# A transformer block with two expert layers: the gate and the residual ride with the gathered row in both layers

### Which function is being tuned?

```python
# x: (4, 1024, 256) float32; 8 experts, hidden width 512; 16 heads of 16
def _L0_ffn_ref(x, Wr, br, W1, b1, W2, b2):
    tokens = x.reshape(-1, d)
    probs = jax.nn.softmax(tokens @ Wr + br, axis=-1)
    expert = jnp.argmax(probs, axis=-1)
    max_prob = jnp.take_along_axis(probs, expert[:, None], axis=-1)
    h = jax.nn.relu(jnp.einsum('td,edh->teh', tokens, W1) + b1[None])
    y = jnp.einsum('teh,ehd->ted', h, W2) + b2[None]
    out = jnp.take_along_axis(y, expert[:, None, None], axis=1)[:, 0, :]
    return (out * max_prob).reshape(x.shape)

x = x + 0.5 * ffn(layernorm(x), ...)
x = x + attn(layernorm(x), ...)          # causal, 16 heads
x = x + 0.5 * ffn(layernorm(x), ...)     # the same weights
```

### What was edited?

The table in DRAM that rows are gathered from gets 513 columns in place of 512: normalized row, residual, gate. Both routing stages write the normalized rows and x into it, and then the gate, a column of 4096 single floats at a pitch of 2052 bytes, on the sync engine's queue; the stage ends after these have landed. In layer 0 that adds the store of x (4 MB) to the routing stage and the residual to each gathered row. The expert stage of both layers has eight row buffers, which lie in x's own place in SBUF, and forms finished rows from y, the gathered gate and the gathered residual. The projection loads finished rows straight into x, all four sequences one behind the other, and no longer multiplies and adds. The three gate parts, their marks, their 32 matmuls and the sums behind them leave layer 1's plan.

```diff
+GATE = 2 * D
+BOTH = GATE + 1
+X_RING = 8
@@ route: sync engine
-                    rows = k.xn_rows if first else k.both_rows[:, :, 0:D]
-                    sp.dma_start(rows[bass.ds(b * SEQ_BLOCKS + h * HB, HB), :, :].rearrange("i p d -> p i d"),
+                    sp.dma_start(k.both_rows[:, :, 0:D][bass.ds(b * SEQ_BLOCKS + h * HB, HB), :, :].rearrange("i p d -> p i d"),
@@
+                sp.wait_ge(k.x_rest_in, 16)
+                for b in range(B):
+                    store_x(sp, k, b)
@@
+            sp.wait_ge(gate_made, 1)
+            sp.dma_start(k.both_rows[:, :, GATE:GATE + 1].rearrange("i p a -> p (i a)"),
+                         k.gate[:], allow_slow_non_contiguous=True).then_inc(gate_stored, 16)
+            sp.wait_ge(gate_stored, 16)
+            sp.wait_ge(k.x_stored, 16 * B * (layer + 1))
+            if not first:
                 sp.wait_ge(rest_in, 16 * 2 * E)
-                sp.wait_ge(k.x_stored, 16 * B)
@@ route: vector engine
-            if not first:
-                ordered(nc.vector.tensor_copy(gate_part[0][:], k.gate[:]))
-                ordered(nc.vector.tensor_tensor(gate_left[:], k.gate[:], gate_part[0][:], ALU.subtract))
-                ordered(nc.vector.tensor_copy(gate_part[1][:], gate_left[:]))
-                ordered(nc.vector.tensor_tensor(gate_part[2][:], gate_left[:], gate_part[1][:], ALU.subtract))
+            dve.sem_inc(gate_made, 1)
@@
-            if not first:
-                for n in range(3):
-                    nc.vector.tensor_tensor(at_gate[:, :, n, :], at_block[:, :, 0, :],
-                                            gate_part[n][:].unsqueeze(2).broadcast_to([P, BLOCKS, SLOT_BLOCKS]),
-                                            ALU.mult)
@@
-            if not first:
-                ordered(nc.vector.tensor_copy(k.slot_gate[:], slots_ps[:, 3, :]))
-                for n in (4, 5):
-                    ordered(nc.vector.tensor_tensor(k.slot_gate[:], k.slot_gate[:], slots_ps[:, n, :], ALU.add))
@@ route: tensor engine
-                if not first:
-                    last = nc.tensor.matmul(slots_ps[:, MARKS:, :], at_row[:, j, :], at_gate[:, j, :, :],
-                                            start=False, stop=(j == BLOCKS - 1), skip_group_check=True)
@@ experts
-        RING = 2 * AHEAD if last_stage else AHEAD
-        if last_stage:
-            x_rows = [k.x[:, 2 * u:2 * u + 2, :].rearrange("p a d -> p (a d)") for u in range(RING)]
-        else:
-            x_rows = [sb(f"x_rows{u}", [P, D]) for u in range(RING)]
+        RING = X_RING
+        x_rows = [k.x[:, 4 * u:4 * u + 4, :].rearrange("p a d -> p (a d)")[:, 0:BOTH] for u in range(RING)]
@@ experts: gpsimd
-                    pool.wait_ge(y_copied if last_stage else x_turned, j - (RING - 1))
+                    pool.wait_ge(y_copied, j - (RING - 1))
@@
-                    out=x_rows[u][:, :], out_offset=None, in_=k.both_tok if last_stage else k.xn_tok,
+                    out=x_rows[u][:, :], out_offset=None, in_=k.both_tok,
@@
-                        out=k.y_tok, out_offset=where, in_=y_rows[u][:], in_offset=None).then_inc(y_out[u], 16)
+                    out=k.out_tok if last_stage else k.x1_tok, out_offset=where, in_=y_rows[u][:], in_offset=None,
+                    bounds_check=N_TOK - 1, oob_is_err=False).then_inc(y_out[u], 16)
@@ experts: vector engine
-                if not last_stage:
-                    if not isinstance(j, int) or j >= Y_RING:
-                        dve.wait_ge(y_out[n % Y_RING], 16 * times)
-                    nc.vector.tensor_tensor(y_rows[n % Y_RING][:], y_ps[u][:], bias, ALU.add).then_inc(y_copied, 1)
-                    return
@@
-                nc.vector.scalar_tensor_tensor(y_rows[n % Y_RING][:], y_part[:], k.slot_gate[:, bass.ds(j, 1)],
+                nc.vector.scalar_tensor_tensor(y_rows[n % Y_RING][:], y_part[:], x_rows[n % RING][:, GATE:GATE + 1],
                                                x_rows[n % RING][:, D:2 * D], ALU.mult, ALU.add).then_inc(y_copied, 1)
@@ project: sync engine
-                sp.dma_start(y[:], k.y_rows[bass.ds(b * SEQ_BLOCKS, SEQ_BLOCKS), :, :]
-                             .rearrange("i p d -> p i d")).then_inc(y_in, 16)
+            def load_x1(b):
+                rows = slice(b * SEQ_BLOCKS, (b + 1) * SEQ_BLOCKS)
+                sp.dma_start(k.x[:, rows, :], k.x1_rows[rows, :, :].rearrange("i p d -> p i d")).then_inc(x1_in[b], 16)
@@
-            load_y(1)
+            for b in range(1, B):
+                load_x1(b)
@@ project: vector engine
-                for j in blocks:
-                    nc.vector.scalar_tensor_tensor(
-                        row(b, j), y[:, j, :],
-                        k.gate[:, bass.ds(b * SEQ_BLOCKS + j, 1)], row(b, j), ALU.mult, ALU.add).then_inc(dve_step, 1)
-                dve.wait_ge(dve_step, b * LN_STEPS + (blocks[-1] + 2))
@@ common
-    k.both_tok = nc.dram_tensor("both_tok", (N_TOK, 2 * D), F32).ap()
+    k.both_tok = nc.dram_tensor("both_tok", (N_TOK, BOTH), F32).ap()
```

More of the change, by code:

```diff
@@ L176, in route @@
         unused = sb("unused", [P, SLOT_BLOCKS])
-        gate_left = sb("gate_left", [P, BLOCKS])
-        gate_part = [sb(f"gate_part{n}", [P, BLOCKS], BF16) for n in range(3)]
         slot_f = sb("slot_f", [P, SLOT_BLOCKS])
@@ L194, in route @@
         else:
[L195 to L198, removed]
+            at_block = xn_all[:, 0:SEQ_BLOCKS, :].rearrange("p j d -> p (j d)").bitcast(BF16)[
+                :, 0:BLOCKS * MARKS * SLOT_BLOCKS].rearrange("p (i m s) -> p i m s", m=MARKS, s=SLOT_BLOCKS)
         def xn(b, blocks):
@@ L217, in route @@
         count_ps = ps("count_ps", [P, 2, E, BLOCKS])
-        slots_ps = ps("slots_ps", [P, 2 * MARKS, SLOT_BLOCKS])
+        slots_ps = ps("slots_ps", [P, MARKS, SLOT_BLOCKS])
         b1_ps = ps("b1_ps", [P, E * KH])
@@ L244, in route @@
         rest_in = None if first else sem("rest_in")
+        gate_made = sem("gate_made")
+        gate_stored = sem("gate_stored")
         rounded = sem("rounded") if first else None
@@ L596, in _ @@
                 last = nc.tensor.matmul(slots_ps[:, 0:MARKS, :], at_row[:, j, :], at_block[:, j, :, :],
-                                        start=(j == 0), stop=(j == BLOCKS - 1), skip_group_check=not first)
-                if not first:
-                    last = nc.tensor.matmul(slots_ps[:, MARKS:, :], at_row[:, j, :], at_gate[:, j, :, :],
-                                            start=False, stop=(j == BLOCKS - 1), skip_group_check=True)
+                                        start=(j == 0), stop=(j == BLOCKS - 1))
             last.then_inc(slots_made, 1)
@@ L607, in mixture @@
         k.w2_rest = ctx.enter_context(nc.sbuf_tensor(f"w2_rest_{layer}", [P, E * KH, D], F32R))
-        k.slot_gate = ctx.enter_context(nc.sbuf_tensor(f"slot_gate_{layer}", [P, SLOT_BLOCKS], F32))
         route(nc, k, layer)
@@ L649, in experts @@
         b2_in = sem("b2_in")
-        x_in = [sem(f"slot_x_in{u}") for u in range(RING)]
+        x_in = k.slot_x_in
+        ARRIVED = [layer * 16 * len(range(u, SLOT_BLOCKS, RING)) for u in range(RING)]
         x_turned = sem("x_turned")
@@ L662, in experts @@
         y_copied = sem("y_copied")
-        y_biased = sem("y_biased") if last_stage else None
+        y_biased = sem("y_biased")
         y_out = [sem(f"y_out{u}") for u in range(Y_RING)]
@@ L670, in _ @@
         def _(sp):
-            sp.wait_ge(x_in[AHEAD - 1], 16)
+            sp.wait_ge(x_in[AHEAD - 1], ARRIVED[AHEAD - 1] + 16)
             sp.dma_start(b2[:], k.b2_dram).then_inc(b2_in, 16)
@@ L696, in send @@
                 where = bass.IndirectOffsetOnAxis(ap=k.slot_out[:, j:j + 1], axis=0)
[L697 to L702, removed]
-                        out=k.y_tok, out_offset=where, in_=y_rows[u][:], in_offset=None).then_inc(y_out[u], 16)
+                nc.gpsimd.indirect_dma_start(
+                    out=k.out_tok if last_stage else k.x1_tok, out_offset=where, in_=y_rows[u][:], in_offset=None,
+                    bounds_check=N_TOK - 1, oob_is_err=False).then_inc(y_out[u], 16)
             for j in range(RING):
@@ L846, in turn_x @@
             def turn_x(j, u, times):
-                pe.wait_ge(x_in[u], 16 * times)
+                pe.wait_ge(x_in[u], 16 * times + ARRIVED[u])
                 if not isinstance(j, int) or j > 0:
@@ L877, in down_high @@
                 if not isinstance(j, int) or j > 1:
-                    pe.wait_ge(y_biased if last_stage else y_copied, j - 1)
+                    pe.wait_ge(y_biased, j - 1)
                 passes = [(h_high[u][:, c, :], w[:, bass.ds(e * KH + c, 1), :],
@@ L995, in project @@
         PAIRS = SEQ_BLOCKS // 2
-        y = sb("p_y", [P, SEQ_BLOCKS, D])
         stats = sb("p_stats", [P, SEQ_BLOCKS, 6])
@@ L1027, in project @@
         w_split = sem("p_w_split")
-        y_in = sem("p_y_in")
+        x1_in = [sem(f"p_x1_in{b}") for b in range(B)]
         dve_step = sem("p_dve_step")
@@ L1051, in project @@
```

(40 more changed lines are left out.)

### What did one profiled run look like?

One profiled execution on the slowest core, in us unless ns is written; L12 is line 12 of the kernel. 1 busy time (PEld: TensorE's weight loads), 2 busy tenths in 40 slices (PEclk: granted clock), 3 DMA queues, 4 the chain that ended last, 5 costly groups with the idle time before them and its releaser, 6 DMA issues. The chain is left out here.

```text
span 1130.5 us, 21573 instructions
## 1 busy us (share of the span) xinstructions
PE 943.0 (83%) x6191; PEld 570.5 (50%) x6192; DVE 843.5 (75%) x2181; ACT 569.0 (50%) x993; POOL 367.1 (32%) x529
## 2 busy tenths in 40 slices
PE   4516999945888499999999999999999872599995
PEld 2305888944765233334433344334433341589995
DVE  6794677737999678886888678887885087588885
ACT  3522444423554346665666666665667731144442
POOL 1753455532442112222122112222122201255552
PEclk9657999986999799999999999999999986799998
DMA  8726522213794795454255456543110067333330
GB/s 298 224 73 228 215 75 73 73 47 101 256 302 186 186 149 77 76 77 57 42 111 73 61 75 114 77 77 50 28 57 21 1 221 263 112 106 111 103 102 17
DMA packets 86242, 129.95 MB, mean 115 GB/s; under 512 B 11245, under 2 KB 53263, under 8 KB 85904
## 3 DMA queue, kind: packets, MB, share of 16 engines
q1 hardware_dynamic: 76592, 104.24, 37.5%
q0 software_dynamic: 8736, 24.66, 7.0%
q10 hardware_dynamic: 832, 0.02, 0.0%
HBM read 77.24 MB, written 52.17 MB: 114 GB/s over the span
## 5 line engine op out<-in xcount | busy, mean ns | idle before, releaser
L1562 ACT ACTIVATE p_v<-s_ps 128x1024 f32<-128x1024 f32 (+3 forms) x384 | 300.7, 815 | 163.2 <-PE s_ps L1712 161.2
L974 DVE TENSOR_REDUCE top_scores<-side 128x1 f32<-128x512 f32 (+2 forms) x330 | 211.2, 681 | 52.9 <-PE side L964 31.1
L959 PE MATMUL side<-k,q 96*128 96x512 bf16 (+2 forms) x720 | 207.8, 332 | 10.4 <-DMA k<-k_parts 7.7
L1712 PE MATMUL s_ps<-q,k 99*128 99x512 bf16 (+3 forms) x768 | 189.6, 329 | 10.0 <-DMA q<-top_rows 5.5
L1695 PE MATMUL sum_ps<-p_v,v 128*32 128x512 f32 (+3 forms) x1536 | 165.5, 503 | 2.0 <-POOL p_v L1514 1.9
L1606 DVE CUSTOM_DVE_ANT_0 side<-side,wide_mask 128x384 f32<-128x384 f32 (+1 forms) x240 | 145.1, 643 | 29.0 <-PE side L959 28.9
L1514 POOL TENSOR_SCALAR_AFFINE_SELECT p_v<-p_v 128x256 f32<-128x256 f32 x256 | 102.5, 406 | 187.2 <-ACT p_v L1562 186.1
L959 PEld LDWEIGHTS side<-k,q 96*128 96x128 bf16 x720 | 61.9, 97 | 167.6 <-issue 81.7
L733 ACT CAST h_high<-h_cols 128x256 fp32r<-128x256 f32 x156 | 63.5, 407 | 129.3 <-DVE h_cols L799 121.3
L799 DVE TENSOR_SCALAR h_cols<-h_cols_ps,b_t 128x128 f32<-128x128 f32 x312 | 87.9, 344 | 34.5 <-PE h_cols_ps L868 34.2
L1712 PEld LDWEIGHTS s_ps<-q,k 99*128 99x128 bf16 x768 | 71.8, 99 | 70.8 <-ACT p_v L1562 21.1
(11 more groups left out here) (211 smaller groups left out, 1739.3 us busy)
## 6 DMA issues: line engine op xcount, KB each, us to landing
q<-q_parts SPq DMA_DIRECT2D x96, 128.0 KB, 4.6
k<-k_parts SPq DMA_DIRECT2D x96, 128.0 KB, 7.3
raw<-in_L_ffn_W_dram SPq DMA_DIRECT2D x32, 256.0 KB, 3.1
w_rest_saved<-w_rest SPq DMA_DIRECT2D x16, 512.0 KB, 13.5
v_rows<-p_v SPq DMA_DIRECT2D x16, 512.0 KB, 8.0
v<-v_rows SPq DMA_DIRECT2D x16, 512.0 KB, 9.1
w_rest<-w_rest_saved SPq DMA_DIRECT2D x16, 512.0 KB, 5.7
q_parts<-p_parts SPq DMA_DIRECT2D x8, 768.0 KB, 3.5
```

Of the source, the lines that this page charges most:

```text
L959: last = nc.tensor.matmul(bank[:, m * keys:(m + 1) * keys], q[0:LANES, hd, i * P:(i + 1) * P], kk[0:LANES, hd, h * HALF:h * HALF + keys], ...
L974: return nc.vector.reduce_max(k.top[:, h, hd:hd + len(pieces), i], bank[:, 0:len(pieces) * keys].rearrange("q (m n) -> q m n", n=keys), AX_X)
L1562: nc.scalar.activation(probs[t % 2][:, p, :, 0:n], s_ps[p][:, :, 0:n], ACT.Exp).then_inc(probs_made[p], 1)
L1712: last = nc.tensor.matmul(s_ps[p][:, a, 0:n], kk[G % GROUPS][:, p * 2 + a, j * P:(j + 1) * P], q[G % GROUPS][:, p * 2 + a, first:first + n ...
```

### How fast was the old version?

| | |
|---|---|
| median time | 1130.76 us |
| the profiled execution | 1132.22 us, its span 1130.5 us |
| TensorE matmul busy | 943.0 us (83%) |
| VectorE busy | 843.5 us (75%) |
| mean granted TensorE clock | 0.925 of full speed |
| gather of 128 rows of 1 KB, layer 0 | 2.8 us from issue to landing |
| gather of 128 rows of 2 KB, layer 1 | 3.4 us |
| routing, layer 0 | about 4 to 88 us |
| experts, layer 0 | about 89 to 245 us |
| projection | about 252 to 380 us |
| routing, layer 1 | about 909 to 971 us |
| experts, layer 1 | about 972 us to the end |

### What did the forecast say?

The prediction took VectorE's serial chain ending both routing stages as the bound there, with TensorE nearly idle. It summed 7.3 and 3 us off, 1 and 2 us on, about 7 us faster: 1124 us, range 1112 to 1140.

### What happened to the run time?

Run time went up by 1.2%.

The changed kernel took 1145.66 us (median of four runs, 1142.65 to 1150.57) beside 1131.04 us before: a ratio of 1.0123 (95% interval 1.0100 to 1.0146), slower by 1.2%, and above the forecast range. The profiled spans are 1144.3 and 1130.5 us.

What follows compares the result with a forecast made beforehand.

Steps and rivals of the forecast that it cites:

- the queue free by 79 and 955 us: Sync queue in routing: x's 4.2 MB end near 79 us in layer 0; queue empty at 955 us in layer 1.
- 10 to 11 us with its landing: Routing stages: assumed time for storing the gate's 4096 single floats, which no row priced.
- 9 us of room in each layer: Routing stages: about 9 us left for the gate's store between the emptied queue and the plan or first gather.
- 2 us in layer 0 and next to nothing in layer 1: Routing stages: claimed cost of the gate's store, at 10 to 11 us with its landing.
- The route to the other side: Both routing stages: gate writes take 20 us each, ending some 11 us after the plans; about 1139 us; slower overall 0.23.
- Three products and some small operations: Layer 1's plan on VectorE: gate-part products 6.27 us, four gate operations and three sums about 1 us; 7.3 us removed.
- The expert stages stayed bound by TensorE: Expert stages: finishing fits VectorE's idle time in layer 0, longer rows are fetched eight blocks ahead; TensorE stays the bound.
- The 1 us that the prediction added for the gathers of layer 0: Layer 0's exposed first gather: 3.4 in place of 2.8 us, about 1 us added with the buffers behind it.
- the projection, 3 us forecast: Projection: VectorE loses eight multiply-adds per sequence, gaining about 1 us at each of three changes of sequence, 3 us.
- TensorE's wait for the next sequence's rows: Projection: TensorE waited only 1.02 us at a change of sequence, taken as the limit of the gain there.

### Why was the prediction wrong?

The forecast was about 7 us faster, 1124 us in 1112 to 1140; the kernel became 14.6 us slower, 1145.66 beside 1131.04 us.

**The main cause: rows of 513 floats, 2052 bytes from one to the next, make every store into the table slow, and the routing stages end with these stores.** With rows of 640 floats (2560 bytes), their unused part filled once and everything else of the change kept, the kernel took 1122.13 us, 0.9906 of the kernel before (0.9870 to 0.9941), where the change took 1.0123 of it: some 24 us, with the filling already paid. The store of 4096 single gates landed 29.4 and 30.5 us after its issue at 2052 bytes and 12.3 to 13.5 us after it at 2560, about half of that behind other transfers; by itself it occupied the DMA engines for about 10 us at the one and 2 to 3 us at the other. The first gather came 15.5 and 14.5 us behind its plan at 2052 bytes, and 1.3 and 1.2 us at 2560. Only the stores suffered: the gathers, which read the same rows, landed in 3.4 us at 2048 bytes and at 2052 and in 3.6 us at 2560.

The Trainium skill, "DMA: Bandwidth & Descriptors", How a descriptor splits into AXI transactions, says that a transaction which reads must start on a multiple of 256 bytes, so that a descriptor off it costs extra beats; 2560 is such a multiple and 2052 is not. An estimate from that page: a piece of 1 KB at a pitch of 2052 bytes touches five such blocks in place of four. A 512 KB store of such pieces landed in 8.5 in place of 3.6 us here, and the gathers were not slower, so the trace agrees in direction for the stores only, and that split doesn't account for the size. What happens inside the DMA stays open, and whether a smaller rounding than 2560 bytes would do was not tried.

**The step that failed: the queue free by 79 and 955 us, and then "10 to 11 us with its landing" for the gates, with 9 us of room in each layer, so 2 us in layer 0 and next to nothing in layer 1.** Measured were 14.2 and 13.3 us of added wait behind the two plans. Both halves of the step were off. In layer 0 the queue moved x until about 92 us, 13 us later than forecast, and the gates took 14 us from there to their landing at 105.9 us. In layer 1, whose start was 6 us later than before, bytes were moved until about 969 us, some 8 us late, and the gates took about 15 us from there. The state of the queue had been taken from the kernel before at its own pitch. With rows of 512 floats and no gate column it was right: x was moved by 78.7 us. The price was a guess, since no row had one; at 2560 bytes the gates took 6 to 6.5 us from the last other byte to their landing and cost nothing behind the plan, so the guess lay between the two pitches. One cost was put at nothing: in layer 0 VectorE waited 9.6 in place of 1.2 us for stores of normalized rows, and the plan came 3.7 us later. A row of the kernel before at its own pitch can't price a store at another.

**The route to the other side was named, and undersized.** The prediction's strongest way to a slower kernel was that the tiny writes take 20 us in each layer, so that both stages end 11 us behind their plans, for 1139 us. By its own terms (22 us and 1 us on, 7.3 and 3 us off) that comes to 1143 us. The waits became 14.2 and 13.3 us longer, and the reason was not that the writes are tiny: widened to 512 bytes at 2560 bytes of pitch they landed in 9.8 us, but left single at that pitch they landed in time as well. The Trainium skill, "DMA: Bandwidth & Descriptors", Rules for kernel authors, says that a strided last dimension lowers to one descriptor per element and is to be rearranged. The trace agrees: it has 19754 packets under 512 bytes with the column and 11531 without it, two times 4096 more but for a few; at the even pitch of 2560 bytes they were no cost behind the plan.

**What was right, in part by an offset.** Three products and some small operations that leave layer 1's plan were counted at 7.3 us; that stage's plan became 6.4 us shorter. The rows have 8.3 us leave it and 2.1 us come back: the four comparisons behind the products took 6.70 in place of 4.62 us. The first of them, which now runs beside GpSimd's own product, took 3.30 in place of 1.21 us; no run separates the two. The expert stages stayed bound by TensorE, busy for 126.8 and 126.4 of 130 us in layer 0: they took 162.4 and 161.4 us there and 158.1 and 158.9 us in layer 1. The 1 us that the prediction added for the gathers of layer 0 did not show. Storing the 4 MB of x in layer 0 costs nothing at an even pitch: without the column and with rows of 512 floats the gather left 1.3 us behind the plan.

**What was too small: the projection, 3 us forecast and 13.2 us measured.** The forecast looked only at TensorE's wait for the next sequence's rows (1.02 us). In one period of the kernel before, TensorE waited 3.3 us in all, 1.6 of it for ScalarE's copies of the values, which came late because ScalarE had waited for VectorE's splits. The multiply-adds stood between these splits on a VectorE that was busy for 20.9 of 23.4 us; two of them took 0.87 to 2.63 us there. Without them the period of a sequence fell from 23.4 to 19.6 us, with TensorE busy for 19.0 of it; put back alone they brought it to 23.4 again, and the projection from 117.3 to 130.8 us. This gain of 13 us and the 6 us of the plan were in the result all along, hidden under 31 us of slow stores (14.2, 13.3 and 3.7 us).

### What carries over to other kernels?

When a field is appended to a row in DRAM, look at the pitch that it makes before counting the field's bytes: four bytes more per row doubled the landing time of stores that were not touched, and padding the row gave 24 us back, 4.5 us of filling already paid. A stage that ends with a wait for stores has them on its path as soon as they outlast the plan, so price them at the new pitch. And where an engine works almost without a gap between operations that others wait for, operations taken from it can shorten the period, even if another engine's waits look small.

### What did the runs show of the hardware?

- Stores of 1 KB pieces at a pitch of 2052 bytes: 8.3 to 8.9 us for 512 KB; at 2048 and 2560 bytes 3.5 to 3.7 us, in the same places of the kernel. Gathers of 128 whole rows: 3.4 us at 2048 and 2052 bytes, 3.6 us at 2560.
- 4096 single floats at 2560 bytes of pitch keep the DMA engines busy for 2 to 3 us; at 2052 bytes for about 10 us. The issue itself held the sync engine 5.3 to 8.5 us at 2052 bytes and 0.39 to 2.65 us at 2560.
- After the last gate moved, 3.5 to 5 us passed at either pitch until the store counted as landed. The Trainium skill, "DMA: Bandwidth & Descriptors", Anatomy of one DMA, describes for DMAs on GpSimd's path that the semaphore waits for the confirmed write, with a surprisingly long delay for HBM. These stores left on the sync engine's path, and the trace has such a delay there too, with these numbers.
- Two of the projection's multiply-adds on 128x256 floats took 0.87 us while GpSimd was idle and 1.78 to 2.63 us while GpSimd ran its own products beside them.
